# Score and maximum products from a two-part float32r stack, two heads side by side on the array's halves, instead of a three-part bfloat16 stack, one head at a time

## The chip, the core and the metric

The kernel runs on one core of a Trainium2 chip. A core has a matrix engine (PE, with its weight loads listed apart as PEld), a vector engine (DVE), an activation engine (ACT), GpSimd (POOL) and SyncE (SP), which issues most DMAs. Matrix products go from on-chip memory (SBUF, 128 partitions) to eight result banks (PSUM), 512 float32 columns a partition each. The metric is the device time of one execution in microseconds: 1501.69 us is the median of three runs (1495.62 to 1502.86).

## The reference

A gated block on x of 16 batches x 512 tokens x 256 features, in float32. The first half is attention; the second half routes each token to 2 of 16 experts and adds a shared convolution branch. The change touches the attention half alone:

```
xn = layernorm(x);  per batch, 16 heads of width 16
q, k, v = heads(xn @ Wq + bq), heads(xn @ Wk + bk), heads(xn @ Wv + bv)
y  = softmax(causal(q k^T / 4)) v                      # 512 x 512 scores a head
qc = heads(xn @ Wcq + bcq); kc, vc = heads(ctx @ Wck + bck), heads(ctx @ Wcv + bcv)
y += softmax(qc kc^T / 4) vc                           # 512 x 64 scores a head
x  = x + tanh(g_xattn) * (y @ Wp + bp)
x  = x + tanh(g_ffn) * moe_and_conv(layernorm(x))      # untouched here
```

## The kernel before

The attention phase runs over the 16 batches in a software pipeline; in the body of batch b the projections and row maxima of batch b + 1, the scores of batch b and the output projection and routing of batch b - 1 stand side by side. The features are worked in two halves c = 0, 1 of 8 heads each, and the 8 heads in two groups g of 4.

**Precision.** Queries and keys (`q`, `cq`, `k`, `ck`) are projected to float32 (L1452 to L1455 on PE, L857 on ACT) and split into three bfloat16 parts: high (ACT L866), remainder (DVE L1228, 8 of them a batch), middle (ACT L873), low (POOL L758). The parts go to a DRAM scratch (`qk_scratch`) and come back as a stack of 6 x 16 = 96 rows a head, each part of the query over a part of the key, so that one product with 96 contracted rows is the whole float32-like score. Three more rows hold minus the row maximum, in three bfloat16 parts, against ones: 99 rows.

**Two uses of the stack.** (1) The row maxima of batch b + 1: `max_unit` (L1495, L1502) multiplies 96 rows, query block as stationary operand, into a `vector_bank`; a product of an identity with the causal mask `tri` (L1499) stands ahead of it in the bank, and DVE reduces the bank (L1288) to `nmax`. (2) The scores of batch b: `score_unit` (L1465), key block stationary, 99 rows, into a `scalar_bank`, which ACT exponentiates (L929) into `pt` or `ct`; POOL masks the diagonal blocks (L746). `GROUP` lists the 12 score units of a group: X (cross scores of two heads, 64 columns of the array each), A, B and C (self scores by key block). The exponentials are then multiplied with the values: `pv_cross` L1511 on 64 columns of the array a product, `pv_self` L1529 on 32 columns, four heads on the four quarters.

**Order.** All engines run their own instructions in order. Tables at the file's head (`PREV_UNITS`, `CUR_UNITS`, `NEXT_UNITS`, `ROUTE_STEPS`) say beside which score unit (c, k), k = 0 to 23, each other piece of work stands. `scalar_bank` and `vector_bank` are rings of three banks each: PE claims a bank by waiting until its last reader (ACT, DVE) is done (`claim_s`, `claim_v`). In the `before` kernel each unit claims one bank just ahead of its own products.

## Time and profile before

| | |
|---|---|
| median of three runs | 1501.69 us |
| profiled execution | 1505.97 us, its span 1503.9 us |
| PE, PEld busy | 1416.4 us (94%), 950.6 us (63%) |
| DVE, ACT, POOL busy | 1159.9 us (77%), 901.7 us (60%), 900.5 us (60%) |
| attention, stretch 65 to 1047 us | PE 945.08 of 982.00 us, DVE 799.93, ACT 661.79, POOL 601.42 |

The span is from the first to the last instruction; the remaining 2.07 us of the execution lie around it. A busy PE is counted from issue to the modelled end of each product, and products overlap, so how long PE is kept by a product is read from start to start of neighbouring rows in the timeline, not from its duration.

### The profile page before, as it was taken

What the parts mean: (1) busy time and instruction counts of PE and PEld (TensorE: products, weight loads), DVE (VectorE), ACT (ScalarE), POOL (GpSimd) and SP (SyncE); (2) the same over time, 40 slices, a digit from 0 to 9 for tenths busy, and PEclk for the clock granted to TensorE, in tenths of its full rate; (3) what the DMA queues carried; (4) which work ended last, traced back from release to release, by engine and by line L of the source; (5) the groups of instructions that cost most, each with busy time, mean ns of one, the idle gap of its engine ahead of it and who ended that gap; (6) DMA issues with size and microseconds to landing.
All of it is one profiled execution on the core that took longest, in us unless ns stands there. A gap on an engine that the chain in (4) does not pass through costs nothing.

```text
span 1503.9 us, 36199 instructions
## 1 busy us (share of the span) xinstructions
PE 1416.4 (94%) x11288; PEld 950.6 (63%) x11288; DVE 1159.9 (77%) x3026; ACT 901.7 (60%) x1907; POOL 900.5 (60%) x1643
## 2 busy tenths in 40 slices
PE   4899999999999999999999999999988999999997
PEld 3455565566565565566555665556543889999775
DVE  6777888878787888888787878888844667887685
ACT  3366676766666666766666666767561666666210
POOL 4245475666747575666657475666654566776782
PEclk8999999999999999999999999999998999999998
DMA  6844455445454555445454556455573577555894
GB/s 170 205 134 130 134 147 168 147 139 179 128 169 136 154 141 178 145 137 173 134 172 129 147 146 172 135 156 166 158 210 136 147 225 231 176 173 169 272 329 152
DMA packets 184123, 250.01 MB, mean 166 GB/s; under 512 B 32024, under 2 KB 134560, under 8 KB 183936
## 3 DMA queue, kind: packets, MB, share of 16 engines
q1 hardware_dynamic: 149680, 185.60, 43.8%
q0 software_dynamic: 13008, 36.65, 6.7%
q10 hardware_dynamic: 21248, 25.46, 5.1%
q8 instruction: 94, 1.54, 0.4%
q14 instruction: 93, 0.76, 0.2%
HBM read 150.06 MB, written 95.97 MB: 164 GB/s over the span
## 4 chain that ended last, share of the span: by engine, by line
PE 65%; DVE 18%; ACT 8%; issue 3%; DMA 3%; POOL 1%; SPq 1%; DVEq 0%; POOLq 0%
DVE nmax L1288 8%; PE pv_self L1529 8%; PE vector_bank L2025 7%; PE scalar_bank L1465 7%; PE vector_bank L1502 5%; PE vector_bank L1575 4%; PE vector_bank L1439 3%; PE vector_bank L1499 3%; PE scalar_bank L1452 3%; PE scalar_bank L1453 3%; PE scalar_bank L1455 3%; PE pv_cross L1511 2%; ACT q L857 2%; PE scalar_bank L2012 2%; PE vector_bank L2359 2%
## 5 line engine op out<-in xcount | busy, mean ns | idle before, releaser
L1288 DVE TENSOR_REDUCE nmax<-vector_bank 128x1 f32<-128x384 f32 (+4 forms) x832 | 511.7, 640 | 74.5 <-PE vector_bank L1502 70.1
L929 ACT ACTIVATE pt<-scalar_bank 128x512 f32<-128x512 f32 x640 | 362.6, 605 | 174.7 <-PE scalar_bank L1465 174.3
L746 POOL TENSOR_SCALAR_AFFINE_SELECT pt<-pt 128x256 f32<-128x256 f32 (+1 forms) x640 | 222.4, 362 | 205.8 <-ACT pt L929 183.8
L1465 PE MATMUL scalar_bank<-stack 99*64 99x512 bf16 (+4 forms) x1280 | 284.2, 319 | 1.8 <-ACT ct L929 0.6
L1502 PE MATMUL vector_bank<-stack 96*128 96x128 bf16 (+3 forms) x1024 | 244.0, 301 | 0.0
L1499 PE MATMUL vector_bank<-tri,ident_b 128*128 128x128 bf16 (+2 forms) x704 | 175.2, 249 | 21.6 <-DMA stack<-qk_scratch 10.2
L1854 POOL DMA_INDIRECT rows<-pt x143 | 138.8, 971 | 81.4 <-issue 68.1
L1529 PE MATMUL pv_self<-pt,vst 128*32 128x512 f32 (+3 forms) x2048 | 161.0, 438 | 0.1
L705 POOL DMA_INDIRECT rows<-xn,slot x128 | 132.8, 1037 | 44.2 <-issue 26.3
L1499 PEld LDWEIGHTS vector_bank<-tri,ident_b 128*128 128x128 bf16 x704 | 66.9, 97 | 145.2 <-DVE nmax L1288 63.2
L2025 PE MATMUL vector_bank<-pt 128*128 128x128 f32 x1144 | 151.2, 275 | 0.0
L758 POOL TENSOR_TENSOR parts<-q,parts 128x1600 bf16<-128x1600 f32 x30 | 96.9, 3231 | 81.3 <-ACT parts L873 80.9
L1465 PEld LDWEIGHTS scalar_bank<-stack 99*128 99x128 bf16 (+1 forms) x1280 | 101.4, 100 | 63.5 <-ACT pt L929 22.8
L2025 PEld LDWEIGHTS vector_bank<-pt 128*128 128x128 f32 x1144 | 139.1, 192 | 0.3
L857 ACT ACTIVATE q<-scalar_bank,bias 128x512 f32<-128x512 f32 (+1 forms) x128 | 75.5, 590 | 87.1 <-PE scalar_bank L1455 84.9
L1502 PEld LDWEIGHTS vector_bank<-stack 96*128 96x128 bf16 x1024 | 95.9, 99 | 28.7 <-issue 0.6
L1529 PEld LDWEIGHTS pv_self<-pt,vst 128*32 128x32 f32 x2048 | 52.4, 109 | 83.8 <-issue 60.4
L1953 DVE COPY pt<-stack 128x512 f32 x143 | 71.4, 499 | 33.5 <-issue 28.6
L1228 DVE TENSOR_TENSOR q<-q,parts 128x512 f32<-128x512 f32 (+1 forms) x128 | 82.2, 648 | 14.3 <-ACT parts L866 12.3
L1452 PE MATMUL scalar_bank<-xnT,w_qk 128*128 128x512 f32 x192 | 86.4, 450 | 2.3 <-DVE xnT_low L1073 2.3
L929 ACT ACTIVATE ct<-scalar_bank 128x512 f32<-128x512 f32 x128 | 72.0, 590 | 22.5 <-PE scalar_bank L1465 20.5
L1883 ACT ACTIVATE pt<-pt 128x256 f32<-128x256 f32 x143 | 84.4, 591 | 0.1
(320 smaller groups left out, 2837.8 us busy)
## 6 DMA issues: line engine op xcount, KB each, us to landing
qk_scratch<-parts SPq DMA_DIRECT2D x31, 1200.0 KB, 4.5
stack<-qk_scratch SPq DMA_DIRECT2D x120, 192.0 KB, 3.0
pt<-rows SPq DMA_DIRECT2D x143, 132.0 KB, 2.5
stack<-qk_scratch SPq DMA_DIRECT2D x248, 72.0 KB, 2.6
stack<-qk_scratch SPq DMA_DIRECT2D x124, 128.0 KB, 3.0
stack<-qk_scratch SPq DMA_DIRECT2D x240, 36.0 KB, 2.2
pt<-rows SPq DMA_DIRECT2D x8, 1024.0 KB, 8.7
stack<-rows SPq DMA_DIRECT2D x8, 1024.0 KB, 11.4
```

The costliest lines, as they stand in the source:

```text
L705: pool.indirect_dma_start(out=rows[:, :], out_offset=bass.IndirectOffsetOnAxis(ap=slot[:, i:i + 1], axis=0), in_=src[:, i % QT, :], in_off ...
L746: pool.affine_select(out=v, in_=v, compare_op=ALU.is_ge, fill=0.0, base=0, pattern=pat, channel_multiplier=-1).then_inc(masked, 1)
L857: act.activation(q32[:, cols], bank(kind, b, ("proj", c, i))[:, 0:cols.stop - cols.start], ACT.Identity, bias=bias[:, 2 * i + c:2 * i + c ...
L929: act.activation(dst, bank(kind, b, ("st", c, k))[:, :], ACT.Exp, scale=SCALE).then_inc(scalar_drained, 1)
L1288: dve.tensor_reduce(dst, src, axis=AX, op=ALU.max, negate=True).then_inc(vector_drained, 1)
L1452: pe.matmul(ps[:, :], wq[n][:, k, c, :], xnT[:, k, :], start=(k == 0), stop=False)
L1465: return pe.matmul(out, stack[c][0:rows, head, key0:key0 + nk], stack[c][0:rows, head, q0:q0 + nq], start=True, stop=True, **kw)
L1499: pe.matmul(ps[:, 0:n * w].rearrange("p (h t) -> p h t", t=w)[:, :, qt * P:w], ident_b[:, :], tri[:, 0:n, :], start=True, stop=False, skip ...
L1502: last = pe.matmul(ps[:, i * w:(i + 1) * w], stack[c][0:STACK, h0 + i, qt * P:(qt + 1) * P], stack[c][0:STACK, h0 + i, K0:K0 + w], start=F ...
L1529: last = pe.matmul(pv_self[32 * j:32 * j + 32, kt * P:T], vst[:, c and 1 + b % 2, kt, at:at + 32], src, start=(kt == KT_ORDER[0]), stop=(k ...
L1854: pool.indirect_dma_start(out=self.rows[:, :], out_offset=bass.IndirectOffsetOnAxis(ap=self.xg[r][:, self.C:self.C + 1].bitcast(U32), axis=0),
L2025: last = pe.matmul(psGU[q][:, m * P:(m + 1) * P], self.staged[q][:, c, m, :], self.xT[q][:, c, :], start=(c == 0), stop=(c == KC - 1))
```

## The change

The parts become two float32r values (high by ACT, low by POOL as the difference), and the stack has 3 x 16 = 48 rows a head (high.high, high.low, low.high) plus 2 rows for the maximum. Head pairs h and h + 2 lie on partitions 0 to 49 and 64 to 113 (`stacked`). Two units are made at a time: `mask_maxima` claims two vector banks and writes both masks, `score_pair` claims two scalar banks and alternates the products of the two heads between them, `max_pair` does the same for the maxima. The four remainder steps of DVE and the four middle parts of ACT a half go, as do two POOL steps of the maximum's split. Cross scores of two heads now fill a bank by two accumulated products on all 128 columns of the array, with zero columns in the stack; `q32` and the low part share memory, so ACT's write of the next projection waits for the scratch write. The DRAM scratch holds float32. The unit tables are shifted to the new order.

```diff
-    ALLC = 3 * T + TC
-    Q0, CQ0, K0, KC0 = 0, T, 2 * T, 3 * T
-
-    COLS = (slice(Q0, CQ0), slice(CQ0, K0), slice(K0, KC0), slice(KC0, ALLC))
-    STACK, MROWS = 6 * D, 3
+    Q0, CQ0, K0, KC0 = 0, T, 2 * T, 3 * T + TC
+    ALLC = KC0 + TC
+    ROWC = ALLC + TC
+
+    COLS = (slice(Q0, CQ0), slice(CQ0, K0), slice(K0, K0 + T), slice(KC0, ALLC))
+    STACK, MROWS, HALF = 3 * D, 2, P // 2
...
-    GROUP = [("X", 0), ("X", 1), ("A", 0), ("B", 0), ("A", 1), ("B", 1), ("C", 0),
-             ("A", 2), ("B", 2), ("A", 3), ("B", 3), ("C", 2)]
+    GROUP = [("X", 0), ("X", 1), ("A", 0), ("A", 2), ("A", 1), ("A", 3), ("B", 0), ("B", 2), ("B", 1), ("B", 3),
+             ("C", 0), ("C", 2)]
...
-        for qt in range(QT):
-            n = {0: 4, 1: 2, 2: 1, 3: 1}[qt]
-            MAXU += [("self", qt, h, n) for h in range(HEAD_GROUP * g, HEAD_GROUP * (g + 1), n)]
-        MAXU += [("cross", qt, HEAD_GROUP * g, HEAD_GROUP) for qt in range(0, QT, 2)]
+        for qt, n in ((0, 2), (1, 2), (2, 1), (3, 1)):
+            MAXU += [("self", qt, HEAD_GROUP * g + 2 * a + e, n) for e in range(0, 2, n) for a in range(2)]
+        MAXU += [("cross", 0, HEAD_GROUP * g + 2 * a, 2) for a in range(2)]
...
-    scr = nc.dram_tensor("qk_scratch", (KC, 3, P, ALLC), BF16, kind="Internal").ap()
+    scr = nc.dram_tensor("qk_scratch", (KC, 2, P, ALLC), F32, kind="Internal").ap()
...
-        q32 = sb("q32", [P, ALLC])
-        parts = sb("parts", [P, 3, ALLC], BF16)
-        stack_all = sb("stack", [P, KC, HU, ALLC], BF16)
+        q32 = parts[:, 1, :].bitcast(F32)
...
+        def stacked(c, h, rows):
+
+            at = HALF * (h // 2 % 2)
+            return stack[c][at:at + rows, h // HEAD_GROUP * 2 + h % 2, :]
+
+        def stack_constants(eng, c, done):
+
+            at_once = c == 0
+            eng.memset(stack[c][:, :, ALLC:ROWC].bitcast(F32), 0.0).then_inc(done, 1)
+            for i, at in enumerate((HALF // 2, HALF + HALF // 2)):
+                rows = stack[c][at:at + HALF // 2, :, :].bitcast(F32)
+                for j, (cols, value) in enumerate(((slice(K0, K0 + T), 1.0), (slice(K0 + T, KC0), 0.0), (slice(KC0, ALLC), 1.0))):
+                    if not at_once:
+                        eng.wait_ge(done, 7 + 3 * i + j)
+                    eng.memset(rows[:, :, cols], value).then_inc(done, 1)
+
...
+            def query_side(c, pair):
+
+                rows = scr[c].rearrange("s (d h) t -> (s d) h t", h=HU)
+                at, j = HALF * (pair % 2), pair // 2 * 2
+                for to, n in ((0, 2), (2, 1)):
+                    sp.dma_start(stack[c][at + to * D:at + (to + n) * D, j:j + 2, 0:K0].bitcast(F32),
+                                 rows[0:n * D, 2 * pair:2 * pair + 2, 0:K0]).then_inc(stack_in[c][pair], 16)
+
+            def key_side(c, pair):
+
+                rows = scr[c].rearrange("s (d h) t -> (s d) h t", h=HU)
+                at, j = HALF * (pair % 2), pair // 2 * 2
+                for to, n in ((0, 1), (1, 2)):
+                    sp.dma_start(stack[c][at + to * D:at + (to + n) * D, j:j + 2, K0:ALLC].bitcast(F32),
+                                 rows[0:n * D, 2 * pair:2 * pair + 2, K0:ALLC]).then_inc(stack_in[c][pair], 16)
+
...
-                h, m, l = (mparts[g][:, :, i, :, :] for i in range(MROWS))
-                pool.tensor_copy(h, src).then_inc(msplit_step, 1)
-                pool.wait_ge(msplit_step, 3 * n - 2)
-                pool.tensor_tensor(mres[:, :, :, :], src, h, ALU.subtract).then_inc(msplit_step, 1)
-                pool.wait_ge(msplit_step, 3 * n - 1)
-                pool.sem_inc(passed, 1)
-                pool.tensor_copy(m, mres[:, :, :, :]).then_inc(msplit_step, 1)
-                pool.wait_ge(msplit_step, 3 * n)
-                pool.tensor_tensor(l, mres[:, :, :, :], m, ALU.subtract).then_inc(msplit_done, 1)
+                high, low = (mparts[g][:, :, i, :, :] for i in range(MROWS))
+                pool.tensor_copy(high, src).then_inc(msplit_step, 1)
+                pool.wait_ge(msplit_step, n)
+                pool.tensor_tensor(low, src, high.bitcast(F32), ALU.subtract).then_inc(msplit_done, 1)
...
-                pool.wait_ge(m_ready, 4 * SPLIT.upto(kind, b, c))
-                pool.tensor_tensor(parts[:, 2, :], q32[:, :], parts[:, 1, :], ALU.subtract).then_inc(split_done, 1)
+                pool.wait_ge(h_ready, 4 * SPLIT.upto(kind, b, c))
+                pool.tensor_tensor(parts[:, 1, :], q32[:, :], parts[:, 0, :].bitcast(F32), ALU.subtract).then_inc(split_done, 1)
...
+                    act.activation(q32[:, cols], bank(kind, b, ("proj", c, i))[:, 0:cols.stop - cols.start], ACT.Identity,
+                                   bias=bias[:, 2 * i + c:2 * i + c + 1]).then_inc(scalar_drained, 1)
+
+                    act.wait_ge(scalar_drained, SU.upto(kind, b, ("proj", c, i)))
                     act.activation(parts[:, 0, cols], q32[:, cols], ACT.Copy).then_inc(h_ready, 1)
-                    if i in (1, 2):
-                        middle_part(kind, b, c, i - 1)
-
-            def middle_part(kind, b, c, i):
-
-                act.wait_ge(r_ready, 4 * SPLIT.upto(kind, b, c) - 3 + i)
-                act.activation(parts[:, 1, COLS[i]], q32[:, COLS[i]], ACT.Copy).then_inc(m_ready, 1)
...
+            def score_pair(kind, b, c, k):
+
+                g, units = k // len(GROUP), [GROUP[(k + i) % len(GROUP)] for i in range(2)]
+                what = units[0][0]
+                banks = [claim_s(kind, b, ("st", c, k + i)) for i in range(2)]
+                def mm(out, head, key0, q0, nq, start=True, stop=True):
+                    of = stacked(c, HEAD_GROUP * g + head, rows)
+                    return pe.matmul(out, of[:, key0:key0 + P], of[:, q0:q0 + nq], start=start, stop=stop)
+
+                last = [None, None]
+                for step in range({"X": 2, "A": 1, "B": 2, "C": 2}[what]):
+                    for i, (_, j) in enumerate(units):
+                        ps = banks[i]
+                        if what == "X":
+                            last[i] = mm(ps[:, :], 2 * j + step, KC0 - step * TC, CQ0, T, start=(step == 0), stop=(step == 1))
+                        elif what == "A":
+                            last[i] = mm(ps[:, :], j, K0, Q0, T)
+                        elif what == "B":
+                            at, n = ((0, 3), (3, 1))[step]
+                            last[i] = mm(ps[:, at * P:(at + n) * P], j, K0 + (1 if step == 0 else 3) * P, Q0 + (T - n * P), n * P)
+                        else:
+                            last[i] = mm(ps[:, step * 2 * P:(step + 1) * 2 * P], j + step, K0 + 2 * P, Q0 + 2 * P, 2 * P)
+                for ins in last:
+                    ins.then_inc(scalar_filled, 1)
+
+            def mask_maxima(kind, b, c, k):
+
+                banks = []
+                for i in range(2):
+                    what, qt, _, n = MAXU[k + i]
+                    ps = claim_v(kind, b, ("sm", c, k + i))
+                    banks.append(ps)
+                    if what == "self":
+                        w = (qt + 1) * P
+                        pe.matmul(ps[:, 0:n * w].rearrange("p (h t) -> p h t", t=w)[:, :, qt * P:w], ident_b[:, :],
+                                  tri[:, 0:n, :], start=True, stop=False, skip_group_check=True)
+                return banks
+
+            def max_pair(kind, b, c, k, banks):
+
+                what, qt, _, n = MAXU[k]
+                last = [None, None]
+                steps = [(q, e) for q in range(QT) for e in range(n)] if what == "cross" else [(qt, e) for e in range(n)]
+                for at, (q, e) in enumerate(steps):
+                    for i in range(2):
+                        of = stacked(c, MAXU[k + i][2] + e, STACK)
+                        if what == "cross":
+                            last[i] = pe.matmul(banks[i][:, at * TC:(at + 1) * TC], of[:, CQ0 + q * P:CQ0 + (q + 1) * P], of[:, KC0:ALLC],
+                                                start=True, stop=True)
+                        else:
+                            w = (qt + 1) * P
+                            last[i] = pe.matmul(banks[i][:, e * w:(e + 1) * w], of[:, Q0 + q * P:Q0 + (q + 1) * P], of[:, K0:K0 + w],
+                                                start=False, stop=(e == n - 1), skip_group_check=True)
+                for ins in last:
+                    ins.then_inc(vector_filled, 1)
...
+            def side_by_side(kind, b, c, k):
+
+                maxima = [name for name in besides(kind, c, k) if name[0] == "sm"][::2]
+                scores = PARTS[kind][1]
+                if scores and k == len(GROUP):
+                    pe.wait_ge(m_in[c][1], 16 * HEAD_GROUP * (b + 1))
+                for n, (_, of, u) in enumerate(maxima):
+                    banks = mask_maxima(kind, b, of, u)
+                    if scores and n == 0:
+                        score_pair(kind, b, c, k)
+                    max_pair(kind, b, of, u, banks)
+                if scores and not maxima:
+                    score_pair(kind, b, c, k)
...
-                for k in range(NST):
+                for k in range(0, NST, 2):
+                    side_by_side(kind, b, c, k)
                     if cur:
-                        narrow_products(kind, b, c, k)
-                    if nxt and (c, k) == CTX_UNIT:
+                        value_sums(kind, b, c, k)
+                    if nxt and CTX_UNIT in ((c, k), (c, k + 1)):
                         transpose_context(kind, b, ("xc",), LN.upto(kind, b, 0) + 1)
-                    beside(kind, b, c, k)
+                    for name in besides(kind, c, k):
+                        if name[0] != "sm":
+                            other_unit(kind, b, c, k, name)
                     if kind == "post":
...
```

How this moves instructions: PE in the second half of a batch, from the second score unit on. L1465 is the score product, L1499 the mask and L1502 the maximum, L1415 a transpose of the split maxima and L1529 the value products; before:

```order
L1465 MATMUL scalar_bank<-stack 128x512
L1499 MATMUL vector_bank<-tri,ident_b 128x128
L1502 MATMUL vector_bank<-stack 128x512
L1415 MATMUL vector_bank<-ident_b,mparts 96x128
L1465 MATMUL scalar_bank<-stack 128x384
L1465 MATMUL scalar_bank<-stack 128x128
L1529 MATMUL pv_self<-pt,vst 32x512 x4
L1529 MATMUL pv_self<-pt,vst 32x384 x4
```

The same place in the changed kernel, with bank numbers (L1489 mask, L1457 score, L1506 maximum, L1533 value products):

```order
L1489 MATMUL vector_bank1<-tri,ident_b 128x128
L1489 MATMUL vector_bank2<-tri,ident_b 128x128
L1457 MATMUL scalar_bank2<-stack 128x512
L1457 MATMUL scalar_bank0<-stack 128x512
L1506 MATMUL vector_bank1<-stack 128x512
L1506 MATMUL vector_bank2<-stack 128x512
L1533 MATMUL pv_self<-pt1,vst 32x512 x4
L1533 MATMUL pv_self<-pt1,vst 32x384 x4
```

The four stack products now stand together between masks, which use the whole array, and value products on quarters of its columns; both banks of each ring are claimed ahead of them.

DVE at the projections of a half (L1288 is the reduction of a maximum bank, L1228 the remainder), before:

```order
L1288 TENSOR_REDUCE nmax<-vector_bank 128x4
L1288 TENSOR_REDUCE nmax<-vector_bank 128x2
L1228 TENSOR_TENSOR q<-q,parts 128x512
L1288 TENSOR_REDUCE nmax<-vector_bank 128x2
L1288 TENSOR_REDUCE nmax<-vector_bank 128x1
L1228 TENSOR_TENSOR q<-q,parts 128x512
```

and in the changed kernel (L1281 is the reduction):

```order
L1281 TENSOR_REDUCE nmax<-vector_bank 128x2 x4
L1281 TENSOR_REDUCE nmax<-vector_bank 128x1 x2
```

The remainders between the reductions are gone, and a four-head bank has become two banks of two heads.

## Rows read from the trace of the kernel before

**Rows 1.** The page: busy time of engines, and the last chain by engine.

```profile
PE 1416.4 (94%) x11288; PEld 950.6 (63%) x11288; DVE 1159.9 (77%) x3026; ACT 901.7 (60%) x1907; POOL 900.5 (60%) x1643
...
PE 65%; DVE 18%; ACT 8%; issue 3%; DMA 3%; POOL 1%; SPq 1%; DVEq 0%; POOLq 0%
```

**Rows 2.** Busy time by stretch, one batch of attention; its columns stand first.

```profile
core 0: us, PE busy (x) PEld busy (x) DVE busy (x) ACT busy (x) POOL busy (x), PEclk, DMA share, GB/s
...
465.62:533.56 67.94, 65.52 (x572) 40.75 (x571) 55.72 (x152) 45.60 (x91) 42.55 (x88) 1.00 0.52 151
```

**Rows 3.** Groups of PE by form, that batch (xcount | busy us, mean ns | idle).

```profile
L1465 PE MATMUL scalar_bank<-stack 99*128 99x512 bf16 x16 | 6.1, 382 | 0.0
L1502 PE MATMUL vector_bank<-stack 96*128 96x512 bf16 x16 | 6.1, 380 | 0.0
...
L1495 PE MATMUL vector_bank<-stack 96*128 96x64 bf16 x64 | 3.2, 192 | 0.0
...
L1465 PE MATMUL scalar_bank<-stack 99*64 99x512 bf16 x16 | 2.5, 392 | 0.0
```

**Rows 4.** Timeline of PE in that batch (start us, duration us, engine, what).

```profile
499.83 0.38 PE L1465 MATMUL scalar_bank<-stack 99*128 99x384 bf16 x2
500.15 1.71 PE L1529 MATMUL pv_self<-pt,vst 128*32 128x512 f32 x16
501.79 0.39 PE L1465 MATMUL scalar_bank<-stack 99*128 99x512 bf16 x1
...
502.30 0.38 PE L1465 MATMUL scalar_bank<-stack 99*128 99x384 bf16 x2
502.52 0.22 PE L1499 MATMUL vector_bank<-tri,ident_b 128*128 128x128 bf16 x1
502.57 0.38 PE L1502 MATMUL vector_bank<-stack 96*128 96x512 bf16 x1
502.79 0.38 PE L1465 MATMUL scalar_bank<-stack 99*128 99x256 bf16 x2
503.01 0.40 PE L1495 MATMUL vector_bank<-stack 96*128 96x64 bf16 x8
503.25 0.65 PE L1439 MATMUL vector_bank<-ident,usum 128*128 128x128 f32 x4
...
505.62 0.40 PE L1403 MATMUL vector_bank<-w_v_low,xnT 128*128 128x256 f32 x2
505.86 0.40 PE L1403 MATMUL vector_bank<-w_v,xnT_low 128*128 128x256 f32 x2
```

**Rows 5.** Timeline of PE at the batch's start.

```profile
464.71 0.61 PE L1455 MATMUL scalar_bank<-xnT_low,w_qk 128*128 128x512 f32 x2
465.16 0.23 PE L1499 MATMUL vector_bank<-tri,ident_b 128*128 128x128 bf16 x1
...
465.88 0.63 PE L1465 MATMUL scalar_bank<-stack 99*64 99x512 bf16 x4
466.44 0.23 PE L1499 MATMUL vector_bank<-tri,ident_b 128*128 128x128 bf16 x1
```

**Rows 6.** Groups of weight loads by form, that batch.

```profile
L1502 PEld LDWEIGHTS vector_bank<-stack 96*128 96x128 bf16 x64 | 6.0, 98 | 1.8
...
L1529 PEld LDWEIGHTS pv_self<-pt,vst 128*32 128x32 f32 x128 | 3.3, 109 | 5.2 <-issue 3.8 <-ACT usum L884 0.8 <-POOL pt L746 0.6
...
L1403 PEld LDWEIGHTS vector_bank<-w_v,xnT_low 128*128 128x128 f32 x8 | 1.2, 190 | 0.0
```

**Rows 7.** Groups of DVE by form, that batch.

```profile
L1288 DVE TENSOR_REDUCE nmax<-vector_bank 128x1 f32<-128x512 f32 x16 | 10.8, 683 | 3.8 <-PE vector_bank L1502 3.8
...
L1228 DVE TENSOR_TENSOR q<-q,parts 128x512 f32<-128x512 f32 x7 | 5.7, 815 | 0.1
```

**Rows 8.** Waits in that batch (who <- for whom: us in total, times, longest).

```profile
PEld vector_bank L1499 <- DVE nmax L1288: 3.6, 7, 0.8
```

**Rows 9.** Timeline at the program's start.

```profile
1.34 1.98 DVE L999 MEMSET stack<- 32x2304 int32 x1 [1.34 <-PEq L2429]
```

More of the change, by code:

```diff
@@ L174, in besides @@
             out += [("sm", 1 - c, u) for u in BESIDE[c][k]]
-        for table, on in ((PREV_UNITS, prev), (CUR_UNITS, cur), (NEXT_UNITS, nxt)):
-            if on and (c, k) in table:
-                out.append(table[c, k])
+        for at in ((c, k), (c, k + 1)):
+            for table, on in ((PREV_UNITS, prev), (CUR_UNITS, cur), (NEXT_UNITS, nxt)):
+                if on and at in table:
+                    out.append(table[at])
         return out
@@ L314, in attention_phase @@
         raw_v = pt[0][:, 4, :].rearrange("p (k c) -> p k c", k=KC)
-        PAIR_OF_ONES = 0x3F803F80
-        one_rows = [stack[c][96:128, :, K0:ALLC].bitcast(I32) for c in range(KC)]
         passed = sem("passed")
@@ L1490, in max_unit @@
                             pe.wait_ge(stack_in[c][pair], stack_count(pair, fills))
-                ps = claim_v(kind, b, ("sm", c, k))
-                if what == "cross":
-                    for i in range(2 * n):
-                        q, h = qt + i // n, h0 + i % n
-                        last = pe.matmul(ps[:, i * TC:(i + 1) * TC], stack[c][0:STACK, h, CQ0 + q * P:CQ0 + (q + 1) * P],
-                                         stack[c][0:STACK, h, KC0:KC0 + TC], start=True, stop=True)
-                else:
-                    w = (qt + 1) * P
-                    pe.matmul(ps[:, 0:n * w].rearrange("p (h t) -> p h t", t=w)[:, :, qt * P:w], ident_b[:, :],
-                              tri[:, 0:n, :], start=True, stop=False, skip_group_check=True)
-                    for i in range(n):
-                        last = pe.matmul(ps[:, i * w:(i + 1) * w], stack[c][0:STACK, h0 + i, qt * P:(qt + 1) * P],
-                                         stack[c][0:STACK, h0 + i, K0:K0 + w], start=False, stop=(i == n - 1),
-                                         skip_group_check=True)
```

275 lines of the change are left out of this document (108 added, 167 removed).

## The prediction

> **What bounds the kernel now.** I read the page first: PE is busy 94% of the span and holds 65% of the chain that ended last, so PE is the engine to price [rows 1]. Busy is no measure of how long PE is kept, so I went to one batch of the attention phase by stretch: it lasts 67.94 us, DVE works 55.72, ACT 45.60 and POOL 42.55 of it, at the full granted clock (1.00, the level of 2.4 GHz) [rows 2]. These three have slack; PE seldom waits: its masks wait 3.6 us a batch for DVE [rows 8]. Sixteen batches are worked, so 1 us a batch is 16 us, about 1% of the time.
>
> What PE does is then priced from start to start in its timeline [rows 4]. A bfloat16 stack product of 512 columns keeps it 0.22 us (502.57 to 502.79); 384 and 128 columns together 0.22 (502.30 to 502.52), so 0.165 and 0.055; two of 256 columns 0.22; eight of 64 columns 0.24, so 0.03 each. The change touches these alone, and the switches between them.
>
> **What the products cost now.** Counts from the program, a batch: of scores and maxima together 32 products of 512 columns, 32 of 384, 32 of 128, 32 of 256 and 64 of 64, besides 16 cross scores of 512 columns that run in twos on halves of the columns; the groups of 16, 16, 64 and 16 stand in [rows 3]. At the prices above: 32 x 0.22 = 7.0, 32 x 0.165 = 5.3, 32 x 0.055 = 1.8, 32 x 0.11 = 3.5, 64 x 0.03 = 1.9, the 16 cross scores 8 x 0.22 = 1.8. Sum 21.3 us a batch.
>
> **What they cost after.** The same work becomes 208 products in 104 pairs, one on each half of the rows. No row of before shows two products on halves of the rows. The nearest rows show tiles on parts of the columns: sixteen value products on quarters of the array, of 512 and 384 columns, take 1.64 us in all (500.15 to 501.79), 0.10 each, where one alone of 512 columns takes 0.22 [rows 4]. So products on disjoint tiles do run together, and I take the pairs to do so. The bound on the other side is no overlap at all.
>
> What keeps a pair is then the larger of its columns and its weight load. A float32r product costs a little more per column: two of 512 columns take 0.45 us (464.71 to 465.16), 0.225 each [rows 5], two of 256 columns 0.24, 0.12 each [rows 4]. The weight load is the dearer part: a load of 128 bfloat16 columns lasts 98 ns, of 128 float32r columns 190, of 32 float32 columns 109 [rows 6]. The last two differ by 81 ns over 96 columns, 0.84 ns a column, which makes 0.11 us for 128 columns behind a fixed latency. A load can't take more than 0.12, since the 256-column products each have one and follow at 0.12. It takes over from the columns wherever these are few: 24 pairs of 512 columns at 0.225 = 5.4, 16 of 384 at 0.17 = 2.7, 16 of 256 at 0.12 = 1.9, and 16 of 128 and 32 of 64 at 0.11 = 5.3. Sum 15.3 us, 6.0 less than before. So halving the rows does not halve the time: the cross maxima, 64 columns wide, go from 1.9 to 3.5 us.
>
> **The switches.** PE's array is in one division at a time, and a change of it costs. From a score product on the whole array to the value products on quarters: 499.83 to 500.15 is 0.32 where the columns take 0.22, so 0.10 [rows 4]. Four cross scores on halves take 0.56 up to the next mask (465.88 to 466.44) where the columns take 0.44, so 0.12 with the small load that follows [rows 5]. Counted in PE's order over one batch, before has 25 such changes and the changed kernel 72: each step goes mask (whole array), scores and maxima (halves of rows), then value products or the other work. 47 more x 0.12 = 5.6 us. Besides, behind a change the first weight load is not hidden, and 29 of the 72 lead into the row halves, with a float32r load of 0.11 instead of the 0.03 or so that the 0.12 already holds: 29 x 0.08 = 2.3 us. Sum of both 7.9 us. Bounds: nothing, if division by rows is free, and 0.20 a change, some 13 us, if both drain and load stand bare each time.
>
> The Trainium skill, "TensorEngine Tiling (Array Packing)", section "Tiling Modes", says that changing the tiling mode, not just the tile, drains TensorE, and it lists two tiles of 64 rows as a mode. By that rule all 47 pay; by the rows, which show the cost for column tiles only, it could as well be none, and the sum would be that of the first rival. I go with the cost, since it is what the two changes that are shown pay.
>
> PE, then: -6.0 + 7.9 = +1.9 us a batch.
>
> **What goes elsewhere.** DVE loses eight remainders, 5.7 us for seven [rows 7], ACT as many middle parts, POOL two small steps of each split. None of these engines sets the pace, so the work itself is worth nothing; what it can give is PE's wait for DVE, at most 3.6 us [rows 8]. Against it, each step now claims two of three banks at once ahead of its masks, with the scores queued behind: PE can't start a pair until DVE is done with the first bank of the pair before, a reduction of 0.68 us [rows 7]. Where little other work lies between two pairs (some 8 of the 24 steps of a batch) up to 0.6 us are exposed, 5 us at most. Bounds -3.6 and +5; they nearly cancel, and I take nothing. The DMAs carry 0.6 MB more a half (float32 scratch of 1,664 columns for bfloat16 of 1,600 in three parts), on engines busy 52% of a batch [rows 2]: hidden, as they are needed a half batch later; if not, some 1 us a batch. At the start the constants of the stack grow from 2,304 to 5,376 columns on 32 to 128 partitions, at 1.98 us for 2,304 [rows 9] 2.6 us more on DVE and on POOL, ahead of the first statistics; the shorter split gives about as much back before the first scores. Nothing, with 3 us either way.
>
> **Sum.** 16 x 1.9 = +30 us. The profiled execution took 1505.97 us (span 1503.9 and 2.07 around it), 4.3 above the median of 1501.69; from the median the forecast is 1532 us, 2% slower.
>
> **Rivals.**
> 1. The division by rows costs no drain, or the array hides it. For it: nothing in the rows speaks of rows, and the row halves have no column wiring to change. Against it: both changes that are shown cost the same. Then -6.0 a batch stands alone, about 2 of it lost again to DVE (55.72 - 5.7 = 50 us of work in some 62, behind claims of two): -4 x 16 = -64, 1438 us. It decides as soon as a change with its load costs under 6.0 / 47 = 0.13 us instead of 0.17.
> 2. The pairs' products overlap but their weight loads take turns. For it: one load in the rows never stands beside another of 128 columns. Against it: the quarters' 32-column loads, at 109 ns each, don't hold up the 0.10 us a product. Then a pair costs 0.22 at least: 24 x 0.225 + 80 x 0.22 = 23.0 us, 7.7 more: +9.6 x 16, 1655 us.
> 3. No overlap by rows at all, so that the change doesn't do what it says: 48 x 0.225 + 32 x 0.17 + 32 x 0.12 + 96 x 0.11 = 30.6, with the switches +17.2 x 16, 1777 us.
> 4. The claims of two banks serialise PE and DVE at every light step: the forecast plus 5 x 16, 1612 us.
>
> The Trainium skill, "TensorE: Matmul & The Clock Gate", section "Part 3: Packing small matmuls — row/col tiling", gives a measured 3.07 times for four row tiles of 512 columns. As an estimate from that page, two tiles at the same efficiency (77%) would put a 512-column pair at 0.29 instead of 0.225, 1.6 us a batch and 25 us in all, between the forecast and rival 4. No row here shows it.
>
> **Chances.** Forecast, with its own range 1500 to 1590 for the waits: 0.45. Rival 1: 0.32, its upper end, where half the drain is paid, close to no change. Rival 2: 0.08; rival 3: 0.07; rival 4: 0.08. I count within 0.5% (7.5 us, about what a measurement of this kernel can tell from no change) 0.05 of the forecast and 0.05 of rival 1. So faster 0.27 + 0.04 for a mixture in which DVE's relief decides = 0.31, same 0.10, slower 0.59. The range is 1435 to 1655: it leaves out rival 3, half of rival 2 and the lower half of rival 1's spread.
>
> **What would show it.** Right, if in the trace after two stack products start within hundredths of a microsecond, pairs of 64 columns follow at 0.11, and each first pair behind a mask starts 0.1 after the columns before it end. Wrong at the switches, if that gap is missing; wrong at the pairs, if two products of 512 columns take 0.44 or pairs of 64 columns 0.22; wrong at the waits, if masks wait over 4 us a batch for DVE.

## The result: 1793.94 us, and the profile after

The changed kernel takes 1793.94 us (median of ten runs, 1785.92 to 1801.04) against 1501.65 us: 1.1947 times as long, interval 1.192 to 1.1975. The forecast was 1532 us with a range of 1435 to 1655; the time lies above both. The profiled execution is 284.5 us of span longer (1788.4 against 1503.9).

The page of the changed kernel: busy time by engine, PE and its granted clock in 40 slices, and the last chain by engine.

```profile
PE 1599.4 (89%) x11352; PEld 1060.3 (59%) x11352; DVE 1146.6 (64%) x2969; ACT 854.0 (48%) x1779; POOL 884.6 (49%) x1521
...
PE   4799898889898989889999889889889799999997
...
PEclk8688988989998999898899998998998899999999
...
PE 71%; DVE 20%; ACT 3%; issue 3%; DMA 2%; POOL 1%; SPq 0%; DVEq 0%; POOLq 0%; ACTq 0%
```

PE's share of the span fell from 94% [rows 1] to 89%, in a longer span: it waits. And the row of the clock, which in the kernel before is all nines through the attention phase (65 to 1047 us),

```profile
PEclk8999999999999999999999999999998999999998
```

dips to 8 all through it. One batch by stretch, columns first, answers to [rows 2]:

```profile
core 0: us, PE busy (x) PEld busy (x) DVE busy (x) ACT busy (x) POOL busy (x), PEclk, DMA share, GB/s
587.14:671.75 84.61, 75.91 (x577) 46.09 (x575) 54.92 (x147) 42.63 (x83) 41.37 (x80) 0.92 0.58 136
```

84.61 us for a batch in place of 67.94; PE idle for 8.7 of them instead of 2.4; clock 0.92, so for part of the time PE ran at 1.2 GHz. DVE, ACT and POOL work less in it than before: none of them has become the bound by its busy share. What PE waits for is in the waits of this batch (who <- for whom: us in total, times, longest), the first row against [rows 8]:

```profile
engine line waited for: us in total, times, longest us
...
PEld vector_bank L1489 <- DVE nmax L1281: 8.8, 17, 0.9
...
PE vector_bank L1489 <- DVE nmax L1281: 4.3, 12, 0.7
...
PEld vector_bank L1429 <- DVE nmax L1281: 2.0, 3, 0.9
...
PEld scalar_bank L1457 <- DVE nmax L1281: 1.7, 2, 1.2
```

The masks wait 17 times, 8.8 us, where they waited 7 times, 3.6 us. (The rows of PEld and PE overlap: one wait can be seen by both.) A row of PEld is the wait of the weight load; PE may still be on the products before it. In the kernel before it mostly was. From 200 to 1100 us the waits list PE itself twice ahead of a mask,

```profile
PE vector_bank L1499 <- DVE nmax L1288: 0.4, 2, 0.2
```

and in the changed kernel 70 times from 400 to 900 us alone:

```profile
PE vector_bank L1489 <- DVE nmax L1281: 25.4, 70, 0.7
```

How such a wait comes about is in the timeline of all engines (start us, duration us, engine, what; in brackets the idle time before and what ended it):

```profile
602.08 0.73 PE L1457 MATMUL scalar_bank<-stack 50*128 50x512 f32 x4
...
602.64 0.40 PE L1506 MATMUL vector_bank<-stack 48*128 48x256 f32 x4
...
602.97 1.08 PE L1515 MATMUL pv_cross<-ct,vcst 128*64 128x512 f32 x4
...
603.08 1.29 DVE L1281 TENSOR_REDUCE nmax<-vector_bank 128x2 f32<-128x512 f32 x2 [0.65 <-PE vector_bank L1506]
...
603.98 0.29 PE L1489 MATMUL vector_bank<-tri,ident_b 128*128 128x128 bf16 x2
...
604.20 0.50 PE L1457 MATMUL scalar_bank<-stack 50*128 50x512 f32 x2
...
604.53 0.34 PE L1506 MATMUL vector_bank<-stack 48*128 48x384 f32 x2
...
604.80 0.23 PE L1489 MATMUL vector_bank<-tri,ident_b 128*128 128x128 bf16 x1
604.91 1.02 DVE L1281 TENSOR_REDUCE nmax<-vector_bank 128x1 f32<-128x384 f32 x2 [0.54 <-PE vector_bank L1506]
...
605.52 0.23 PE L1489 MATMUL vector_bank<-tri,ident_b 128*128 128x128 bf16 x1 [0.49 <-DVE nmax L1281]
...
605.68 0.50 PE L1457 MATMUL scalar_bank<-stack 50*128 50x512 f32 x2
```

Scores (604.20) and maxima (604.53) of two heads run as pairs, and both vector banks fill at the same moment. DVE then reads one after the other (1.02 us for both from 604.91). PE has one free bank of three and puts the first mask there (604.80); for the second it needs a bank that DVE is still reading, and it idles 0.49 us (to 605.52), with the next scores queued behind the mask. Nothing heavy stands between these two steps, so nothing covers it.

The clock follows. Four stretches of 4 us around 590 us:

```profile
584.00:588.00 4.00, 4.00 (x24) 2.39 (x22) 2.10 (x4) 2.59 (x5) 3.83 (x6) 1.00 0.63 208
588.00:592.00 4.00, 2.68 (x16) 1.20 (x13) 1.42 (x4) 2.69 (x8) 1.87 (x7) 0.90 0.11 41
592.00:596.00 4.00, 4.00 (x22) 2.95 (x21) 2.04 (x4) 3.08 (x6) 3.97 (x2) 0.68 0.23 75
596.00:600.00 4.00, 4.00 (x34) 3.33 (x33) 3.49 (x8) 1.14 (x3) 2.91 (x9) 1.00 0.70 283
```

PE is busy 2.68 of 4 us (588 to 592: the scores wait for ACT, both masks for DVE); the granted clock falls from 2.4 to 1.2 GHz in there (0.90 in the mean) and stays low for most of the next stretch (0.68), in which PE is busy throughout.

**Where the time went.** I priced every product of seven middle batches as the prediction did (columns at the full clock; 0.095 us a change of division; the first weight load behind it, 0.105 us if float32r), and counted what lies above that price as low clock where the granted clock was 0.50, at most the price again, and the rest as waits. The border between the last two columns is drawn by this rule and is good to some 2 us; their sum is firmer. These are sums worked out from the trace, us a batch:

| kernel | batch | PE's own work | of it changes | waits | low clock |
|---|---|---|---|---|---|
| before | 68.2 | 61.0 | 3.1 | 7.0 | 0.2 |
| changed | 85.0 | 63.5 | 10.9 | 15.6 | 6.0 |
| difference | +16.9 | +2.5 | +7.8 | +8.6 | +5.8 |

16 x 16.9 = 270 of the 284.5 us. The forecast had +1.9 in the third column and nothing in the last two.

### The profile page after: what moved, and what is told of

The parts are those of the page before. It is cut to its first block, busy times and chain, and to the rows that moved or that the text cites. A ratio compares the mean times of both kernels' runs of the same rounds, so it can differ in the third digit from the quotient of the medians.

```text
span 1788.4 us, 36018 instructions
## 1 busy us (share of the span) xinstructions
PE 1599.4 (89%) x11352; PEld 1060.3 (59%) x11352; DVE 1146.6 (64%) x2969; ACT 854.0 (48%) x1779; POOL 884.6 (49%) x1521
## 4 chain that ended last, share of the span: by engine, by line
PE 71%; DVE 20%; ACT 3%; issue 3%; DMA 2%; POOL 1%; SPq 0%; DVEq 0%; POOLq 0%; ACTq 0%
DVE nmax L1281 10%; PE scalar_bank L1457 9%; PE pv_self L1533 9%; PE vector_bank L2035 6%; PE vector_bank L1506 5%; PE vector_bank L1393 4%; PE vector_bank L1502 4%; PE vector_bank L1489 4%; PE vector_bank L1579 4%; PE vector_bank L1429 3%; PE scalar_bank L1442 3%; PE scalar_bank L1443 2%; PE scalar_bank L1445 2%; PE pv_cross L1515 2%; DVE place L1148 2%
## 5 line engine op out<-in xcount | busy, mean ns | idle before, releaser
L1281 DVE TENSOR_REDUCE nmax<-vector_bank 128x1 f32<-128x384 f32 (+4 forms) x896 | 507.2, 608 | 300.7 <-PE vector_bank L1506 254.7
L1457 PE MATMUL scalar_bank<-stack 50*128 50x512 f32 (+3 forms) x1280 | 225.2, 414 | 28.6 <-DVE nmax L1281 13.5
L1489 PE MATMUL vector_bank<-tri,ident_b 128*128 128x128 bf16 (+1 forms) x768 | 158.6, 250 | 90.9 <-DVE nmax L1281 71.5
L1489 PEld LDWEIGHTS vector_bank<-tri,ident_b 128*128 128x128 bf16 x768 | 65.5, 100 | 205.9 <-DVE nmax L1281 144.3
L1533 PE MATMUL pv_self<-pt,vst 128*32 128x512 f32 (+3 forms) x2048 | 184.9, 491 | 0.0
L1457 PEld LDWEIGHTS scalar_bank<-stack 50*128 50x128 f32 x1280 | 112.6, 203 | 94.5 <-DVE nmax L1281 28.4
L1506 PE MATMUL vector_bank<-stack 48*128 48x128 f32 (+3 forms) x1024 | 167.1, 363 | 0.0
L870 ACT ACTIVATE parts<-scalar_bank,bias 128x512 f32<-128x512 f32 (+1 forms) x128 | 75.4, 589 | 136.3 <-PE scalar_bank L1445 104.4
L771 POOL TENSOR_TENSOR parts<-parts 128x1664 fp32r<-128x1664 f32 x30 | 111.8, 3727 | 50.4 <-ACT parts L874 50.1
L1533 PEld LDWEIGHTS pv_self<-pt,vst 128*32 128x32 f32 x2048 | 58.3, 120 | 94.9 <-issue 72.0
L1506 PEld LDWEIGHTS vector_bank<-stack 48*128 48x128 f32 x1024 | 95.8, 197 | 20.0 <-issue 10.4
L1429 PE MATMUL vector_bank<-ident,usum 128*128 128x128 f32 x512 | 85.2, 299 | 14.5 <-DVE nmax L1281 14.5
L1963 DVE COPY pt<-late_stack 128x512 f32 x143 | 71.5, 500 | 32.1 <-issue 27.6
L1429 PEld LDWEIGHTS vector_bank<-ident,usum 128*128 128x128 f32 x512 | 60.4, 149 | 45.6 <-DVE nmax L1281 33.7
```

The lines of the kernel that those rows point to most:

```text
L1281: dve.tensor_reduce(dst, src, axis=AX, op=ALU.max, negate=True).then_inc(vector_drained, 1)
L1429: last = pe.transpose(ps[:, t * P:(t + 1) * P], usum[w, g][:, t * P:(t + 1) * P], ident[:, :])
L1457: return pe.matmul(out, of[:, key0:key0 + P], of[:, q0:q0 + nq], start=start, stop=stop)
L1489: pe.matmul(ps[:, 0:n * w].rearrange("p (h t) -> p h t", t=w)[:, :, qt * P:w], ident_b[:, :], tri[:, 0:n, :], start=True, stop=False, skip ...
L1506: last[i] = pe.matmul(banks[i][:, e * w:(e + 1) * w], of[:, Q0 + q * P:Q0 + (q + 1) * P], of[:, K0:K0 + w], start=False, stop=(e == n - 1) ...
L1533: last = pe.matmul(pv_self[32 * j:32 * j + 32, kt * P:T], vst[:, c and 1 + b % 2, kt, at:at + 32], src, start=(kt == KT_ORDER[0]), stop=(k ...
```

## The experiments

The theory after this reading, called "theory" in the expectations: two claims at once on rings of three banks leave PE one bank of slack; its waits for DVE and ACT grow, and the clock falls behind them. Rival A: the half-row products and their changes are PE's cost. Rival B: half-row products lower the clock by themselves. Each kernel below was timed in three rounds beside the kernel before. Experiments 2, 3, 6 and 7 were run first, then 1, 4, 5 and 10, then 8 and 9. The row under most of them is the stretch from 400 to 900 us (columns as above). For the kernel before it reads:

```profile
400.00:900.00 500.00, 481.45 (x4180) 299.21 (x4181) 408.35 (x1103) 335.46 (x664) 313.38 (x645) 1.00 0.51 150
```

and for the changed kernel:

```profile
400.00:900.00 500.00, 449.69 (x3365) 279.28 (x3365) 319.66 (x851) 249.26 (x481) 244.64 (x465) 0.91 0.57 135
```

**1. The claims alone, in the kernel before.** `claim_s` and `claim_v`:

```diff
-                n = SU.upto(kind, b, name) - RING
+                n = SU.upto(kind, b, name) - (RING - 1)
...
-                before_it = VU.occupant(kind, b, name, RING)
+                before_it = VU.occupant(kind, b, name, RING - 1)
```

> The kernel before, one edit: PE claims a bank of either ring only when the unit two before (not three before) has been read, so each ring has one bank of slack, as two claims at once leave in the changed kernel; products, masks and units are those of before. Theory (claims): PE waits 6 to 9 us a batch more and the clock falls under 0.97 in attention, 1590 to 1680 us. Rival A (the claims matter little, the half-row products and their switches are the cause): within 20 us of before, under 1525.

1765.52 us, 1.1748 times before (1.1726 to 1.177), 86 us above the theory's range and far from rival A's.

```profile
400.00:900.00 500.00, 423.49 (x3335) 238.55 (x3335) 351.75 (x892) 274.94 (x531) 247.19 (x506) 0.96 0.41 119
```

The waits of the masks for DVE's reductions in that stretch, in the kernel before:

```profile
PEld vector_bank L1499 <- DVE nmax L1288: 25.9, 51, 0.8
```

in this one (and below it the transposes of the split maxima):

```profile
PEld vector_bank L1499 <- DVE nmax L1288: 45.0, 94, 0.8
...
PE vector_bank L1415 <- DVE nmax L1288: 19.8, 6, 3.3
```

and in the changed kernel:

```profile
PEld vector_bank L1489 <- DVE nmax L1281: 51.4, 99, 0.9
```

51 waits of 25.9 us became 94 of 45.0; the changed kernel has 99 of 51.4. Priced as above: PE's own work 61.1 a batch, as before, waits 21.3, low clock 3.0. Less slack in the rings can cost nearly as much as the whole loss, with not one product changed. It isn't the same edit: here every unit of either ring finds one bank less, the transposes too (19.8 us in 6 waits), there every second unit of scores and maxima. So it shows that the mechanism exists and how large it can be, not what share of the 292 us it has.

**2. DVE's reductions short, in the changed kernel.**

```diff
+                    src = src[:, :, :, 0:16] if what == "cross" else src[:, :, 0:16]
                     dve.tensor_reduce(dst, src, axis=AX, op=ALU.max, negate=True).then_inc(vector_drained, 1)
```

> The changed kernel with DVE's maximum reductions cut to the first 16 columns of each row block, so a reduction takes some 0.1 us in place of 0.55 to 0.69 and a bank comes free at once; the maxima are then over part of the keys. Theory (claims): in the changed kernel PE waits some 13 us a batch, mostly its second mask for the reduction of the pair before, and the clock falls to 1.2 GHz behind those waits; with the reductions short the waits fall to about 4 us a batch, the clock in attention returns to 0.97 or more, and the time is 1520 to 1590 us. Rival A (the half-row products and the switches themselves keep PE longer than forecast): 1720 us or more. Rival B (the clock falls because products on half the rows load the array less, whatever the waits): waits gone, clock still near 0.91, about 1650 us.

1625.05 us, 1.0788 (1.0724 to 1.0852): 169 us of the 292 are gone, but it ends 35 above the theory's range and 25 below rival B's 1650.

```profile
400.00:900.00 500.00, 469.53 (x3791) 297.62 (x3789) 221.87 (x975) 275.46 (x536) 269.45 (x517) 0.96 0.65 153
```

Waits fall from 15.6 to 9.8 us a batch, not to 4, and low clock from 6.0 to 2.9; the clock is 0.96, just short of the theory's 0.97. The shortened reductions still take 0.17 to 0.29 us each, not 0.1.

**3. The control: the same cut in the kernel before** (the same line at L1288).

> The kernel before with the same cut of the reductions: the control. All theories: PE is the bound there and waits 3.6 us a batch for DVE at most, so 1440 to 1500 us; if it gained more than 60 us, the run with short reductions of the changed kernel would show a general relief and not the claims.

1470.73 us, 0.9798 (0.9759 to 0.9837): 32 us, as expected. So 137 of the 169 us of experiment 2 belong to the changed kernel and are no general relief: that much of the loss hangs on PE's waits for DVE and on the clock that goes with them.

**4. ACT's exponentials short as well**, in the changed kernel, batches 1 to 14: 64 of 512 columns are made, and the rest of each tile is left as it was.

```diff
+                n = 64 if kind == "mid" else 512
-                act.activation(dst, bank(kind, b, ("st", c, k))[:, :], ACT.Exp, scale=SCALE).then_inc(scalar_drained, 1)
+                act.activation(dst[:, 0:n], bank(kind, b, ("st", c, k))[:, 0:n], ACT.Exp, scale=SCALE).then_inc(scalar_drained, 1)
```

> The changed kernel with DVE's reductions cut to 16 columns and ACT's exponentials of batches 1 to 14 cut to 64 columns (the rest of their tiles stays as it was), so both rings come free early. In the run with short reductions alone some 9.8 us of waits a batch and 2.9 us of low clock are left, and masks and scores then wait for ACT. Theory (claims on both rings): waits fall to 6 us or less, the clock to 0.98 or more, about 69 us a batch, 1500 to 1545 us, near the forecast of 1532. Rival A: the rest is PE's own, 1600 or more. Rival B (half-row products lower the clock by themselves): clock still 0.96 or less, 1570 to 1600.

1590.21 us, 1.0565 (1.0532 to 1.0599): above the theory's range, under rival A's, and inside rival B's 1570 to 1600, of which the condition (a clock of 0.96 or less) is missed by little:

```profile
400.00:900.00 500.00, 473.94 (x3898) 300.34 (x3896) 226.33 (x997) 165.59 (x557) 275.54 (x543) 0.97 0.66 156
```

A batch takes 73.8 us, 5.6 more than before: PE's own work +2.1, waits +2.0 (9.0), low clock +1.4. These last two, 3.4 us a batch, were not taken apart further, and the same cut of the exponentials was not run in the kernel before.

**5. Whole-array work put into the wait.** In `mask_maxima`, for the first bank:

```diff
                     banks.append(ps)
+                    for _ in range(4 if i == 0 else 0):
+                        pe.matmul(ps[:, 0:2 * P], ident_b[:, :], tri[:, :, :].rearrange("p h t -> p (h t)"), start=True, stop=True)
```

> The changed kernel with four extra bfloat16 products on the whole array, 256 columns each (0.11 us), put into the first of the two claimed vector banks ahead of its mask, whose start overwrites them: 0.44 us of work, 28 times a batch, part of it in the wait for the second bank. Theory (the clock falls because PE idles): the granted clock in attention rises from 0.91 to 0.97 or more, so 6 us of low clock a batch go and some 6 us of work are added: 1750 to 1830 us, no great change in spite of 12 us more work. Rival B (the clock falls with the half-row products): clock stays near 0.91 and the time rises by 80 us or more, 1870 or above.

1756.17 us, 1.1684 (1.1662 to 1.1707): 38 us less than the changed kernel, with 12.2 us a batch more for PE to do.

```profile
400.00:900.00 500.00, 482.10 (x4101) 314.92 (x4102) 326.03 (x881) 256.51 (x491) 244.47 (x472) 1.00 0.59 137
```

The clock is at 1.00, low clock 0.0 a batch, waits 8.0: the added work lay mostly in the waits, and the clock gave back more than the rest of it cost. The low clock is thus a cost of its own. The waits fell to about half and the added products are on the whole array, so the run doesn't tell which of the two raised the clock.

**6. No masks, claims after the scores.**

```diff
-                    if what == "self":
-                        w = (qt + 1) * P
-                        pe.matmul(ps[:, 0:n * w].rearrange("p (h t) -> p h t", t=w)[:, :, qt * P:w], ident_b[:, :],
-                                  tri[:, 0:n, :], start=True, stop=False, skip_group_check=True)
...
-                                            start=False, stop=(e == n - 1), skip_group_check=True)
+                                            start=True, stop=True)
...
-                    banks = mask_maxima(kind, b, of, u)
                     if scores and n == 0:
                         score_pair(kind, b, c, k)
+                    banks = mask_maxima(kind, b, of, u)
                     max_pair(kind, b, of, u, banks)
```

> The changed kernel without the products of the causal mask ahead of the maxima (the maximum is then over the whole block, still an upper bound), the two vector banks claimed after the scores instead of ahead of them. Theory (claims): 48 masks of 0.06 to 0.11 us and 24 to 28 switches a batch go, and DVE gains the scores' time before PE needs its bank: waits 13 to about 6 us, clock above 0.96, in sum some 16 us a batch less, 1500 to 1590 us. Rival A: only masks and switches go, 6 us a batch, about 1690 us. Rival B: the clock stays near 0.91, about 1630 us.

1721.84 us, 1.1427 (1.1372 to 1.1482): 72 less than the changed kernel, 132 above the theory's range. Rival A's 1690, where only masks and switches go, is nearest in time, and rival B's clock near 0.91 came true (0.89). The theory was wrong here on the waits and on the clock:

```profile
400.00:900.00 500.00, 444.67 (x3209) 278.66 (x3208) 340.50 (x900) 256.70 (x500) 251.81 (x484) 0.89 0.59 141
```

Its waits in the same stretch:

```profile
PEld vector_bank L1500 <- DVE nmax L1281: 22.6, 42, 1.0
PEld scalar_bank L1457 <- ACT pt L930: 22.4, 31, 1.5
...
PEld scalar_bank L1457 <- ACT ct L930: 18.4, 19, 1.3
```

DVE's wait fell to 22.6, and ACT's scalar banks, claimed in twos as well, took its place: 22.4 and 18.4. Waits are 15.1 a batch, as if nothing had been done, low clock 7.8; what was won is PE's own work (59.0).

**7. One bank of each ring at a time.** As 6, and a score product of one half beside a maximum product of the other:

```diff
+                for i in range(2):
...
+                    ps, pm = claim_s(kind, b, ("st", c, k + i)), claim_v(kind, b, ("sm", of, u + i))
...
+                    for s in range(max(len(sc), len(ma))):
...
+                            ins = sc[s]()
...
+                            ins = ma[s]()
```

> As the run without masks, and PE now puts a score product of one half of the rows beside a maximum product of the other half, so one scalar and one vector bank are claimed at a time in place of two, while products still run in pairs on the halves. Theory (claims): waits near 4 us a batch as in the kernel before, clock 0.98, 1440 to 1520 us, at least 20 us under the run without masks. Rival A: the claims are worth nothing, the same as the run without masks within 10 us. Rival B: same time as the run without masks, clock near 0.91.

1682.24 us, 1.119 (1.1147 to 1.1232): 40 less than 6, so one of each ring at a time is better than two, yet it is 162 above the theory's range. (Most steps are changed so; the few with two pairs of maxima or none stay as in 6. The edit also changes which products run side by side.)

```profile
400.00:900.00 500.00, 455.36 (x3357) 285.33 (x3356) 354.13 (x941) 270.30 (x526) 260.77 (x496) 0.93 0.63 146
```

Its waits there:

```profile
PEld scalar_bank L1605 <- ACT pt L930: 34.4, 53, 1.6
...
PE scalar_bank L1605 <- DVE nmax L1281: 17.4, 27, 1.4
...
PEld scalar_bank L1605 <- ACT ct L930: 14.1, 19, 0.8
```

Waits are still 12.7. So two claims at once are not the whole of it. My reading, which no run tests by itself: two products side by side are done in about half the time (experiment 8), and where no other work stands between, PE is back at a ring before ACT or DVE is through with a bank, however the claims are cut. Eight result banks are all in use (three in each ring, two for the value products), so no run gave a ring a fourth; and none moved the other work to stand between the light steps.

**8. Pairs on the same half.**

```diff
-    GROUP = [("X", 0), ("X", 1), ("A", 0), ("A", 2), ("A", 1), ("A", 3), ("B", 0), ("B", 2), ("B", 1), ("B", 3),
+    GROUP = [("X", 0), ("X", 1), ("A", 0), ("A", 1), ("A", 2), ("A", 3), ("B", 0), ("B", 1), ("B", 2), ("B", 3),
...
-            MAXU += [("self", qt, HEAD_GROUP * g + 2 * a + e, n) for e in range(0, 2, n) for a in range(2)]
+            MAXU += [("self", qt, HEAD_GROUP * g + 2 * a + e, n) for a in range(2) for e in range(0, 2, n)]
```

> The changed kernel with its units reordered so that the two heads of a step lie on the same half of the rows for the units A and B and for the maxima of the query blocks 2 and 3; X, C and the rest stay in pairs on opposite halves. If pairs on opposite halves run side by side (theory, and the trace of the changed kernel: second pairs of 512 columns follow at 0.23 us), 32 pairs a batch now run one product after the other: two 512-column products 0.45 instead of 0.23, two of 384 0.34 instead of 0.17, some 7 us a batch of PE time, of which the waits for DVE take back a part: 1830 to 1910 us. Rival C (no overlap on the halves is won in time, the third rival of the prediction): 1794 within 15 us.

1970.18 us, 1.3108 (1.3078 to 1.3137), 60 us above the range. PE in its timeline, at the full clock:

```profile
605.48 0.73 PE L1457 MATMUL scalar_bank<-stack 50*128 50x512 f32 x2
606.05 0.63 PE L1506 MATMUL vector_bank<-stack 48*128 48x512 f32 x2
```

Two score products of 512 columns on one half keep PE 0.57 us (605.48 to 606.05); on opposite halves they took 0.33 (604.20 to 604.53 above). So the halves do run side by side, and the third rival falls, though its 1777 us lies nearest to the result.

```profile
400.00:900.00 500.00, 467.61 (x2934) 296.87 (x2932) 282.82 (x752) 219.94 (x423) 212.33 (x400) 0.83 0.50 119
```

Here PE is busy 467.61 of 500 us, more than in the changed kernel, and its clock is lower, 0.83; the expectation had no change of the clock in it. (Products last longer at the lower clock: those of the output projection, L1579, 0.63 us at 1.2 GHz and 0.38 at 2.4 in this run. So the busy time is in part the clock's effect.)

**9. Masks after the scores.**

```diff
-                    banks = mask_maxima(kind, b, of, u)
                     if scores and n == 0:
                         score_pair(kind, b, c, k)
+                    banks = mask_maxima(kind, b, of, u)
```

> The changed kernel with one order changed: the scores of a step ahead of its masks, so that both vector banks are claimed after the scores and DVE has the time of the scores for its reduction. Theory: the mask waits fall from about 6 to 2 us a batch, ACT's rise by 1 to 2, and 24 more changes between whole array and row halves cost 24 x 0.2 = 4.8 us; the clock rises a little: about the same, 1750 to 1810 us. Rival A (switches and products decide, waits do not): 16 x 4.8 = 77 us more, 1870.

Its four runs took 1772.72, 1804.54, 1817.01 and 1824.54 us, too far apart for an interval. Two lie in the theory's range and two just above it, all under rival A's 1870; more isn't read from them.

**10. A version that beats both: the kernel before without its masks.**

```diff
-                    pe.matmul(ps[:, 0:n * w].rearrange("p (h t) -> p h t", t=w)[:, :, qt * P:w], ident_b[:, :],
-                              tri[:, 0:n, :], start=True, stop=False, skip_group_check=True)
...
-                                         stack[c][0:STACK, h0 + i, K0:K0 + w], start=False, stop=(i == n - 1),
-                                         skip_group_check=True)
+                                         stack[c][0:STACK, h0 + i, K0:K0 + w], start=True, stop=True)
```

> The kernel before without the mask products ahead of its maxima (the maximum over the whole diagonal block is still an upper bound). PE is the bound, 44 masks a batch keep it 3.75 us: 16 x 3.75 = 60 us less, about 1440 us. Rival: DVE, at 55.7 us of work in then 64, holds PE up and takes half of it back, about 1470. That PE's time per batch is what counts while the waits are short, as the theory has it, would be shown by the first.

1485.45 us, 0.9875 (0.9849 to 0.99): faster than both, but by 18 us and not 60. Neither 1440 nor the rival's 1470 is met; the rival's reason, that DVE takes part of it back, is nearer:

```profile
400.00:900.00 500.00, 471.82 (x3951) 282.13 (x3952) 415.86 (x1132) 341.33 (x679) 322.66 (x652) 1.00 0.53 155
```

PE's own work fell by 3.5 to 57.5 a batch, as expected (3.75); waits rose from 7.0 to 9.2.

## Why the prediction was wrong, step by step

- **The products: right.** Pairs start together (in the trace the second of a pair of 512 columns starts 3 or 4 ns after the first); the two pairs of 512 columns at 602.08 take 0.56 us, 0.33 for the first, as at 604.20, and so 0.23 for the second, as forecast, and not the 0.29 of the prediction's other estimate; cross maxima follow at 0.11 in the trace. Products came to 5.3 us less a batch (2.5 less 7.8), against 6.0.
- **The switches: right.** From a mask of 128 columns to the first pair 0.16 us (605.52 to 605.68) where the columns take 0.055, so 0.10 of drain, and the first pair behind it takes 0.33 and not 0.23, so 0.10 of bare load: together the 0.12 + 0.08 of the forecast. At these prices the 25 changes of before and the 72 of the changed kernel make +7.8 us a batch, against +7.9. The first rival falls. The Trainium skill, "TensorEngine Tiling (Array Packing)", "Tiling Modes", has a change of mode drain the engine; the trace agrees for row halves, at 0.10 us.
- **The waits: the step that failed.** "Bounds -3.6 and +5; they nearly cancel, and I take nothing." Measured +8.6, and the sign that I had set for this step, masks that wait over 4 us a batch, stands at 8.8. Three things were wrong in the term. The -3.6 was mostly not there to win: [rows 8] is the wait of a weight load, PE's own waits ahead of its masks come to 0.4 us in 900, and with all reductions cut short the kernel before gained 2.0 us a batch (experiment 3: 32 us). The price of one wait was about right (0.6 us; 8.8 us in 17 waits are 0.52), but the count was not: I took 8 light steps of 24 from the lists of work, and 17 masks a batch wait. And I looked at the claim of the vector ring alone; the scalar ring is claimed in twos too, and experiment 6 shows that ACT's wait takes over when DVE's goes. The deeper fault is in how I argued: "these three have slack", from busy shares of 55.72, 45.60 and 42.55 in 67.94 us. A busy share tells that an engine can keep up on average; whether it does at each step is a matter of the banks between it and PE, and experiment 1 takes one of them away and loses 262 us with the same work.
- **The clock: not in the forecast.** 5.8 us a batch, 93 us in all. Every price was taken at 2.4 GHz because before ran at 1.00. No rival had a clock either, so the worst case written down for the waits (1612) was too low even where its mechanism was right.
- **Rival 4 came nearest in mechanism.** It had PE wait for DVE at light steps, 0.08 of the chance, and a price of 5 us for what came to 14.4 with the clock. It had neither ACT's waits nor the clock. Shown is that PE's waits for its readers and the low clock make up most of the loss (experiments 2 to 5); how much of the waits is due to the claims in twos, as rival 4 says, and how much to pairs that fill two banks in the time of one, stays open (experiments 6 and 7).
- **A bound that doesn't add up.** At 0.20 a change 47 more changes are 9.4 us, not the 13 written down as the upper bound of the switches; nothing rests on it.
- **What else was said to be free** was: the first projection of context starts 2.3 us later (22.8 against 20.5 us), inside the 3 us given. The larger DMAs stayed hidden: through the attention phase PE's weight loads waited 0.2 us for a DMA, and PE itself not at all.

## What to carry to other kernels

When a change claims more of a ring at once, count what is left for the reader behind it, step by step, and not from busy shares: with three banks and two claimed, one is left. Read whether a wait is the weight load's or PE's own before you count on winning it back. Price a new wait twice, once as idle time and once as what the matrix engine loses if its clock falls after it. And of a rival that comes out near the time, test the mechanism before believing it: 1777 us was the nearest number and the wrong cause.

## What was not expected of the hardware

The granted clock did not follow PE's waits alone. With whole-array products and 21.3 us of waits a batch (experiment 1) it was 0.96 at 423.49 us busy of 500; with pairs on halves and 15.6 us of waits 0.91 at 449.69; with much of the work on one half at a time 0.83 at 467.61; and with whole-array work added 1.00 at 482.10. So rival B may have a part in it, and the theory's "behind the waits" doesn't explain all four rows: experiment 5 both fills waits and adds whole-array work, and can't part the two. The Trainium skill, "TensorE: Matmul & The Clock Gate", section "A second HAM failure mode: psum-queue depth-cycling", tells of short idle times between groups of products, as result banks are cycled, that make the clock swing; the changed kernel (0.91 against 1.00) agrees. In the first three of these four rows products on half of the array's rows go with a lower clock at a higher busy time; that the one causes the other is not shown.
